# Five of 69 weight chunks loaded in two transfers, of 124 and of four partitions

## What was changed

The loads of chunks 10, 16, 22, 28 and 34 are issued as two transfers, one of partitions 0 to 123 and one of partitions 124 to 127, on the same queue and at the same place in ScalarE's program. The first goes over four DMA engines, with 31 partitions each, and the second over four with one each; an unparted load goes over all 16, with eight partitions each. The wait for a chunk counts both transfers.

```diff
+PARTED = (10, 16, 22, 28, 34)
+PART = 124
...
+        def w_parts(c):
+            return [slice(0, PART), slice(PART, P)] if c in PARTED else [slice(0, P)]
+
+        def w_landed(c):
+
+            return sum(16 * len(w_parts(k)) for k in range(c % W_SLOTS, c + 1, W_SLOTS))
+
...
             def load_w(c):
                 act.wait_ge(w_split, W_CHUNK * (c - W_SLOTS + 1))
-                act.dma_start(w_sb[c % W_SLOTS][:], w[:, c * W_CHUNK:(c + 1) * W_CHUNK, :]).then_inc(
-                    w_loaded[c % W_SLOTS], 16)
+                for rows in w_parts(c):
+                    act.dma_start(w_sb[c % W_SLOTS][rows], w[rows, c * W_CHUNK:(c + 1) * W_CHUNK, :]).then_inc(
+                        w_loaded[c % W_SLOTS], 16)
...
             def round_w(q):
                 c = q // W_CHUNK
                 if q % W_CHUNK == 0:
-                    act.wait_ge(w_loaded[c % W_SLOTS], 16 * (c // W_SLOTS + 1))
+                    act.wait_ge(w_loaded[c % W_SLOTS], w_landed(c))
```

## What the kernel has to compute

```python
pairs = np.array(list(itertools.combinations(range(F), 2)))   # F = 24
pi, pj = pairs[:, 0], pairs[:, 1]
xi, xj = x[:, pi, :], x[:, pj, :]                # x: (2048, 24, 128)
p = jnp.einsum('bpe,pef->bpf', xi, W) * xj       # W: (276, 128, 128)
```

## The kernel as it stood

| | |
|---|---|
| time of the profiled execution | 816.59 us |
| span of its trace | 814.7 us |
| busy: TensorE matmul, VectorE, GpSimd, ScalarE | 768.9, 687.6, 266.3, 163.2 us |
| read and written in HBM | 47.45 MB, 289.41 MB |
| mean rate of the DMA engines | 414 GB/s |
| TensorE idle before L287, ended by VectorE L384 | 20.0 us |
| VectorE idle before L384, ended by output stores | 64.5 us |
| chain that ended last | PE 59%, DMA 31%, DVE 6% |

### One profiled run, no edit

How to read it: one execution, slowest core, us unless ns; L and a number is a source line. 1 busy time by engine, 2 the same in 40 slices (tenths; PEclk the granted TensorE clock), 3 DMA queues, 4 the chain that set the end, 5 groups by cost and what they waited for, 6 DMA issues and landing times.

```text
span 814.7 us, 9242 instructions
## 1 busy us (share of the span) xinstructions
PE 768.9 (94%) x3312; PEld 624.3 (77%) x3312; DVE 687.6 (84%) x587; ACT 163.2 (20%) x409; POOL 266.3 (33%) x379
## 2 busy tenths in 40 slices
PE   6999999999999989979989898999999999999994
PEld 4888888888888768767777676778888888888883
DVE  3999999899998868868777786899999999999894
ACT  5322222212221111202211222131221212212200
POOL 6643333323332231313313332342332333223310
PEclk9999999999999989999999999999999999999998
DMA  8999999999999999999999999999999999999997
GB/s 344 427 430 426 426 430 428 428 429 425 427 429 426 431 426 426 430 426 416 407 402 401 406 401 366 393 387 409 411 429 426 418 425 429 415 425 432 427 421 309
DMA packets 37773, 337.46 MB, mean 414 GB/s; under 512 B 4192, under 2 KB 4192, under 8 KB 14048
## 3 DMA queue, kind: packets, MB, share of 16 engines
q1 hardware_dynamic: 25488, 299.64, 87.0%
q10 hardware_dynamic: 12240, 37.23, 12.3%
HBM read 47.45 MB, written 289.41 MB: 413 GB/s over the span
## 4 chain that ended last, share of the span: by engine, by line
PE 59%; DMA 31%; DVE 6%; issue 1%; POOL 1%; ACT 0%; DVEq 0%
DMA out_dram<-pages 31%; PE prod_ps L287 20%; PE prod_ps L288 20%; PE prod_ps L289 20%; DVE pages L384 5%; DMA pages<-x_dram 0%; DVE x_lo L359 0%; POOL x_lo L251 0%; POOL w_lo L243 0%; DVE pages L389 0%; ACT x_hi L328 0%; DVEq L161 0%
## 5 line engine op out<-in xcount | busy, mean ns | idle before, releaser
L384 DVE TENSOR_TENSOR pages<-prod_ps,pages 128x1024 f32<-128x1024 f32 x550 | 646.5, 1217 | 88.7 <-DMA out_dram<-pages 64.5
L287 PE MATMUL prod_ps<-x_hi,w_hi 128*128 128x512 f32 x1104 | 436.5, 395 | 34.2 <-DVE pages L384 20.0
L288 PE MATMUL prod_ps<-x_lo,w_hi 128*128 128x512 f32 x1104 | 433.4, 393 | 0.0
L289 PE MATMUL prod_ps<-x_hi,w_lo 128*128 128x512 f32 x1104 | 433.2, 392 | 0.0
L243 POOL TENSOR_TENSOR w_lo<-w_sb,w_hi 128x128 fp32r<-128x128 f32 x276 | 131.7, 478 | 492.7 <-ACT w_hi L315 492.7
L287 PEld LDWEIGHTS prod_ps<-x_hi,w_hi 128*128 128x128 f32 x1104 | 209.3, 190 | 92.0 <-issue 32.4
L289 PEld LDWEIGHTS prod_ps<-x_hi,w_lo 128*128 128x128 f32 x1104 | 209.3, 190 | 44.5
L288 PEld LDWEIGHTS prod_ps<-x_lo,w_hi 128*128 128x128 f32 x1104 | 209.6, 190 | 41.9
L315 ACT CAST w_hi<-w_sb 128x128 fp32r<-128x128 f32 x276 | 82.2, 299 | 598.2 <-PE prod_ps L289 596.2
L251 POOL TENSOR_TENSOR x_lo<-pages,x_hi 128x512 fp32r<-128x512 f32 x99 | 136.0, 1376 | 31.2 <-ACT x_hi L328 28.0
L328 ACT CAST x_hi<-pages 128x512 fp32r<-128x512 f32 x132 | 81.8, 622 | 27.6 <-PE prod_ps L289 14.0
## 6 DMA issues: line engine op xcount, KB each, us to landing
out_dram<-pages SPq DMA_DIRECT2D x117, 2048.0 KB, 18.9
out_dram<-pages SPq DMA_DIRECT2D x41, 1024.0 KB, 12.1
pages<-x_dram ACTq DMA_DIRECT2D x19, 1024.0 KB, 11.8
w_sb<-w_dram ACTq DMA_DIRECT2D x66, 256.0 KB, 9.8
pages<-x_dram SPq DMA_DIRECT2D x8, 1024.0 KB, 15.2
pages<-x_dram SPq DMA_DIRECT2D x4, 256.0 KB, 4.0
out_dram<-pages SPq DMA_DIRECT2D x4, 256.0 KB, 9.4
w_sb<-w_dram SPq DMA_DIRECT2D x3, 256.0 KB, 5.4
```

The costliest lines, as they stand in the source:

```text
L287: nc.tensor.matmul(prods[:, cols(b)], hi[:], x_hi[g % X_SLOTS][:], start=True, stop=False)
L288: nc.tensor.matmul(prods[:, cols(b)], hi[:], x_lo[g % X_SLOTS][:], start=False, stop=False)
L289: nc.tensor.matmul(prods[:, cols(b)], lo[:], x_hi[g % X_SLOTS][:], start=False, stop=True).then_inc(prod_ready, 1)
L384: nc.vector.tensor_tensor(page[k][:, half], prod_ps[q % 2][:, half], src[:, half], ALU.mult).then_inc(piece_done, 1)
```

## Expected

The prediction took VectorE alternating with output stores as the bound from about 225 to 540 us, TensorE elsewhere. From 816.4 us it took 3.1 us, gave back some tenths for late chunks, and forecast 813.9 us, range 811 to 823.

## Timing with the edit

The edit hardly moved the run time (+0.5%).

The kernel with five parted chunks took 820.17 us (median of six runs, 819.81 to 821.64), the kernel before 816.34 us: a ratio of 1.005, 95% interval 1.0037 to 1.0063. It is slower by 3.8 us. The profiled execution took 820.47 us with a span of 818.6 us.

A forecast was written before the change was run, and what follows sets the result against it.

The forecast's parts named there:

- The stretch where stores set the pace: From about 225 to 540 us VectorE and output stores alternate in the chain of waits; outside it TensorE sets the pace.
- One burdened engine: In the DMA transfers, likelier not one of the four with parted chunks; five chunks relieve it by 3.1 us.
- the burden is the fetching of instructions: Instruction queue q8 moves 0.44 MB; carried by one engine, that is about 16 us of its time.
- The room of the four engines: The four engines carrying parted chunks absorb their 9.2 us of added work, as they are not the burdened ones.
- The landing of a parted chunk: For late chunks, a landing of 9.8 us becomes perhaps three times that with 31 descriptors per engine.
- some tenths back: Late chunks return some tenths of a us of the gain, against seven pairs of lead and four of split W.
- The way to the other side that I named: Engines evenly loaded or burdened one among the four; every store waits, most of 9.2 us added, about 824 us; slower 0.28.

## Review

### Why the prediction was wrong

The main cause of the measured outcome: the parted chunks of W land only after 24 to 30 us, and make loads of x late in two ways, in their issue, as ScalarE waits for W first, and in their landing, behind the chunk on its four engines. So TensorE stalls at four row changes (where the next field i begins), and in the last three stalls the DMA engines run out of stores. They lose 11.2 us of transfer between 280 and 440 us, and only 6.3 us come back until 540 us. The last pair ends 4.5 us later, the measured time is 3.8 us longer. That the losses belong to single chunks was shown by parting fewer: 280 to 320 us loses most where chunk 22 is parted (381 GB/s with five parted, 360 with 16, 22 and 28, against 428 and 426 with other chunks parted, and 397 where it is whole but late), 400 to 440 us falls to 360 GB/s only where chunk 34 is parted (with five, and with 28 and 34, against 407 and 422 without it). Two or three parted chunks were faster than none, 813.9 to 814.4 us against about 816.2: they lost 0.2 to 6.5 us of transfer up to 440 us, and regained more.

Point by point:

- The stretch where stores set the pace, to about 540 us, and TensorE from there to the end: right. All differences between the kernels stand by pair 174, at about 520 us, to within 0.6 us; only the two kernels with loads of x issued earlier still change behind it.
- One burdened engine, not among the four that carry the parted chunks, which the change relieves by 3.1 us: its first part was right. Before, one engine landed last, by 4 to 9 us from 200 to 500 us. In the change five landed late, by their number this one and the four. The relief fits the direction of the runs with two chunks parted (814.4 us and 813.9 us), but no run shows it by itself. That the burden is the fetching of instructions was only argued, and the traces speak against it: between 640 and 790 us, in all eleven traces together, the gap between the ninth and the last landing grows from one store to the next by 0.14 us (median of 59) where a packet of the instruction queue lies between their landings, and by 0.15 us (median of 229) where none does, though such a packet, of 16 KB, takes one engine 0.6 us at 26.75 GB/s.
- The room of the four engines, taken as 16 us from the 0.44 MB of the instruction queue, was too large: the lag of the last engine is 4 to 9 us. With five parted chunks the four are at least level with it (the 15th of 16 landed after 22.11 us, the last after 22.87 us, the 11 others by 18.31 us). That by itself does not explain the loss: 8.7 us more work on four engines, with no load late, cost 2.2 us, about what its 0.95 MB take on all 16 together; the same with the five chunks whole and late took 817.4 us (single runs from 815.3 to 822.1), and in the change VectorE waited for stores for only 9.9 us.
- The landing of a parted chunk, about three times 9.8 us, was right: 24.4 to 29.8 us from issue to use, with ScalarE waiting for it. The Trainium skill, page DMA: Bandwidth & Descriptors, section Why a DMA increments its semaphore by 16 and not by 1, says that such a transfer takes the largest number of engines up to 16 that divides its partitions. The trace agrees: 40 fewer semaphore updates (one comes from each engine of a transfer), that is eight instead of 16 for each of the five chunks.
- The price of that lateness, "some tenths back", is the step that failed. I set 29 us against seven pairs of lead and four pairs of split W and left it there. But ScalarE works in program order: while it waits for W (63.9 us in nine waits) it issues and rounds no x, and two loads of x were issued 13.7 and 16.0 us later than before, 8.0 and 9.4 us of which were TensorE's own delay. And loads of x queue behind the chunk: one that was issued on time landed on 12 engines after 12.3 us and on the other four after 20.6 to 21.5 us. The low part of x for a new row (the remainder that TensorE needs beside the rounded x) is not made far ahead, so TensorE stood at the row change, and fell behind by 8.0, 7.4, 6.0 and 10.6 us. In place of some tenths, the net loss was 4.9 us of transfer.
- A late chunk is not a cost of its own. With the same five chunks whole but issued six pairs late, ScalarE waited 66.1 us for W, TensorE fell behind by up to 15.5 us, and the time was 816.03 us, unchanged. The first stall cost next to no transfer in any kernel that had it (423 to 428 GB/s from 180 to 220 us, 427 before), because stores that take about 20 us to land are waiting there. The later ones are paid in transfers that the DMA engines do not make, and with whole chunks, behind which no load of x lands late on four engines, that was about 3 us up to 440 us, all of it regained, instead of 11.2.
- The way to the other side that I named, 824 us because every store waits for overloaded engines, was not what happened: the wait for stores fell by 54.6 us. That the measured time still lies in my range, 811 to 823 us, is luck, as the upper end was meant for that case.

What stays open: which engine lags and why. The landings do not name it; that it is the same one each time is read from the steady growth of the gap. Giving no part of five chunks to one of the 16 engines (parted into 120 and eight) left the lag as it was and the time at 817.3 us. The Trainium skill, page DMA: Bandwidth & Descriptors, section Latency and other measured facts, calls engines 7 and 15 usually slower in traces. No run here names the one that lags. Not shown either is why two parted chunks gain 1.8 to 2.4 us where 1.2 us less work on that engine was to be had; where the stall behind chunk 34 came, the engine caught up during it, which accounts for part. An attempt to take the lateness away with loads of x issued three pairs earlier did not succeed, as they only waited longer behind the chunks; a fourth buffer for W finds no room in SBUF beside the 24 pages, so there is no measurement of it.

### What to carry to other kernels

When a load is moved to fewer engines, count what stands behind it: the loads that queue on the same engines, and the work of the engine that issues and then waits. A stall is cheap as long as transfers wait to be made and dear once the queue is empty, so read it by the rate of the DMA engines in that stretch, and not by the idle time of TensorE. A good dose is found by parting fewer: here two or three chunks gained 0.2 to 0.3% where five lost 0.5%.

### What the runs showed of the hardware

- One of 16 engines falls behind while all are busy: in the kernel before, the gap between the 15th and the last landing of a store grew from 0.4 us at 84 us to 2.5 us at 144 us and 5.5 us at 204 us.
- A gap in the work levels the engines. After the stall behind chunk 34, with only chunks 28 and 34 parted, the last landing came 1.2 us after the 15th (5.6 us before), and the stretch from 440 to 540 us moved 419 GB/s instead of 391. By these rates the stall lost 3.6 us of transfer and 6.5 us came back.
- Beside the stores, an engine takes one row of a chunk between two rows of a store. While chunk 10 is loaded in the kernel after, the packets of its rows start in four series, one row every 0.69 us in each (97.04, 97.73, 98.41 us and so on): a store packet of 16 KB took 0.61 us, a row of 2 KB 0.08 us (medians). So 31 rows take about 21 us, and with the wait for the load ahead in the queue (5.8 us) 27 us, though the rows by themselves are under 3 us of work. Most of a landing is waiting between the packets of the other queue.
